# Ten loads of x and of the weights issued from ScalarE's queue in place of SyncE's

## The diff under test

Ten loads (Wq, Wv, Wo, Wk, and six chunks of x) go from SyncE's program, where each followed the stores of one pair, to ScalarE's queue, at ten places between its evictions and carries. Sizes, tiles, semaphores and the two waits ahead of Wv and Wo stay. SyncE keeps the condition, the first two chunks of x, Wt, the path stores, the masks and the output.

```diff
-                def load_after(h):
-
-                    if h == 0:
-                        sp.dma_start(wq_sb, w_rows(wq)).then_inc(s_wq, 16)
-                    elif h == 1:
-                        load_x(0, 2)
-                    elif h == 2:
-                        sp.wait_ge(s_bk, USE_WT + G)
-                        sp.dma_start(wstage, w_rows(wv)).then_inc(s_wv, 16)
-                    elif h == 3:
-                        load_x(0, 3)
-                    elif h == 4:
-                        load_x(1, 0)
-                    elif h == 5:
-                        sp.wait_ge(s_Up, 1)
-                        sp.dma_start(wq_sb, w_rows(wo)).then_inc(s_wo, 16)
-                    elif h == 6:
-                        sp.dma_start(wk_sb[:, :, :], w_rows(wk)).then_inc(s_wk, 16)
-                    elif h == 7:
-                        load_x(1, 1)
-                    elif h == 8:
-                        load_mask0()
-                    elif h == 9:
-                        load_x(1, 2)
-                    elif h == 10:
-                        load_x(1, 3)
-
                 for h in range(UNITS // PAIR):
                     store_path(PAIR * h)
                     store_path(PAIR * h + 1)
-                    load_after(h)
+                    if h == 8:
+                        load_mask0()
...
+                def load_x(b, c):
+                    act.dma_start(xn[:, b * NT + c * TPC:b * NT + (c + 1) * TPC, :],
+                                  x_t[b, :, c * TPC:(c + 1) * TPC, :]).then_inc(s_xin[b * NC + c], 16)
+
+                def load_wq():
+                    act.dma_start(wq_sb, w_rows(wq)).then_inc(s_wq, 16)
+
+                def load_wv():
+                    act.wait_ge(s_bk, USE_WT + G)
+                    act.dma_start(wstage, w_rows(wv)).then_inc(s_wv, 16)
+
+                def load_wo():
+                    act.wait_ge(s_Up, 1)
+                    act.dma_start(wq_sb, w_rows(wo)).then_inc(s_wo, 16)
+
+                def load_wk():
+                    act.dma_start(wk_sb[:, :, :], w_rows(wk)).then_inc(s_wk, 16)
...
                 pair_evict(2)
+                load_wq()
                 pair_evict(3)
                 weight_evict(wtT, USE_WT)
+                load_x(0, 2)
                 carry(0)
                 weight_evict(wqT, USE_WQ)
+                load_wv()
                 pair_evict(4)
                 carry(1)
                 A_evict(0, 0)
                 back_evict(0, 0)
+                load_x(0, 3)
                 pair_evict(5)
                 carry(2)
                 weight_evict(wvT, USE_WV)
+                load_x(1, 0)
                 carry(3)
                 pair_evict(6)
+                load_wo()
                 A_evict(0, 1)
                 back_evict(0, 1)
                 carry(4)
+                load_wk()
                 pair_evict(7)
                 carry(5)
+                load_x(1, 1)
                 pair_evict(8)
                 A_evict(0, 2)
                 back_evict(0, 2)
                 weight_evict(woT, USE_WO)
                 pair_evict(9)
+                load_x(1, 2)
                 pair_evict(10)
+                load_x(1, 3)
                 pair_evict(11)
```

## The program it belongs to

```python
# x [2, 2048, 512], t = cond [2, 512], mask [2048, 2048] bool, W* [512, 512], 16 heads of e = 32, all fp32
def spikes(inputs, initial_state):                  # serial over 2048 rows
    rates = relu(inputs) * 0.001
    def step(voltage, rate_t):
        for _ in range(4):
            voltage = voltage + rate_t
            spikes = floor(voltage)
            voltage = voltage - spikes
        return voltage, spikes
    return scan(step, initial_state, rates) / 0.001
def attention(x, t, mask, Wq, Wk, Wv, Wt, Wo):
    q, k, v = heads(x @ Wq.T), heads(x @ Wk.T), heads(x @ Wv.T)
    tp = heads(t @ Wt.T)
    a = einsum('bhe,bhse->bhs', tp, q)
    qmod = einsum('bhs,bhse->bhe', a, q)            # the same for every row of the output
    scores = where(mask, einsum('bhe,bhse->bhs', qmod, k) / sqrt(e), neg)
    return (softmax(scores) @ v).reshape(b, seq, d) @ Wo.T
x = x + spikes(x, cond)
return x + attention(x, cond, mask, Wq, Wk, Wv, Wt, Wo)
```

## The kernel as it stood

| | |
|---|---|
| time, median of 3 runs | 249.3 us (248.29 to 252.89) |
| the profiled execution: its own time | 250.68 us |
| its span in the profile | 249.0 us |
| VectorE (DVE) busy | 200.2 us, 80% |
| TensorE (PE) busy | 153.0 us, 61% |
| ScalarE (ACT) busy | 136.2 us, 55% |
| GpSimd (POOL) busy | 127.8 us, 51% |
| HBM read and written | 17.99 MB and 25.18 MB |
| median from issue to landing: path store 512.5 KB, x load 1 MB, gather of voltages | 3.7, 7.7, 3.5 us |

### Its profile

The page is one execution under the profiler, slowest core; times in us unless marked ns, Lnnn a source line. Parts: engine busy times, 40 slices in busy tenths (PEclk is TensorE's granted clock), DMA queues, the critical chain, the costliest instruction groups (busy, mean ns, idle before and its releaser), DMA issues.

```text
span 249.0 us, 3631 instructions
## 1 busy us (share of the span) xinstructions
PE 153.0 (61%) x1128; PEld 99.9 (40%) x1128; DVE 200.2 (80%) x484; ACT 136.2 (55%) x209; POOL 127.8 (51%) x123
## 2 busy tenths in 40 slices
PE   3678399815463148776684029735788779899300
PEld 2468298615342134554221026314465344236100
DVE  1978998979999889899899899999997589522820
ACT  3991766494879194795619278929744331022000
POOL 7257654544557435545357535464527199910520
PEclk9998555775559555879559657985557986999955
DMA  5995645454546657424646404041222885650394
GB/s 145 387 261 196 191 173 170 169 173 159 179 170 221 168 204 182 171 81 169 171 169 169 168 2 172 1 170 60 110 88 88 338 367 215 242 199 3 136 377 168
DMA packets 20311, 43.45 MB, mean 175 GB/s; under 512 B 3192, under 2 KB 5440, under 8 KB 19776
## 3 DMA queue, kind: packets, MB, share of 16 engines
q1 hardware_dynamic: 18240, 43.15, 49.5%
q0 software_dynamic: 2048, 0.04, 0.6%
HBM read 17.99 MB, written 25.18 MB: 173 GB/s over the span
## 4 chain that ended last, share of the span: by engine, by line
DVE 20%; issue 17%; DMA 17%; PE 15%; ACT 14%; POOL 10%; POOLq 1%; DVEq 0%; SPq 0%; ACTq 0%
POOL xn L543 10%; DVE arena L825 10%; DMA out_dram<-arena 8%; DMA picks<-out_dram,picks 7%; ACT arena L624 7%; PE pbk L247 6%; ACT arena L608 3%; PE pM L1321 3%; DVE arena L831 2%; DVE xT L938 2%; PE pin L247 2%; PE pY L265 2%; ACT xT L615 2%; DVE arena L842 1%; PE pAP L258 1%
## 5 line engine op out<-in xcount | busy, mean ns | idle before, releaser
L558 POOL DMA_INDIRECT rstar<-in_x_dram,goods x32 | 50.6, 1580 | 56.6 <-DVE goods L854 36.0
L624 ACT ACTIVATE arena<-arena 128x2056 uint8<-128x2056 f32 x24 | 46.1, 1919 | 31.8 <-DVE arena L928 30.4
L825 DVE TENSOR_TENSOR_SCAN arena<-arena,vend 128x1025 f32<-128x1025 f32 x24 | 56.4, 2352 | 4.4 <-issue 2.9
L566 POOL DMA_INDIRECT picks<-out_dram,picks x32 | 44.6, 1393 | 16.4 <-DMA out_dram<-arena 8.3
L247 PE MATMUL pbk<-ident,xT 128*128 128x128 f32 x192 | 39.9, 364 | 12.1 <-ACT wvT L593 6.5
L247 PEld LDWEIGHTS pbk<-ident,xT 128*128 128x128 f32 x192 | 31.1, 191 | 20.5 <-ACT wvT L593 6.7
L608 ACT ACTIVATE arena<-pin 128x1024 f32<-128x1024 f32 x32 | 33.4, 1044 | 5.3 <-PE pin L247 5.3
L543 POOL TENSOR_TENSOR xn<-xn,arena 128x512 f32<-128x512 f32 x21 | 25.6, 1254 | 19.6 <-ACT arena L708 14.1
L247 PE MATMUL pin<-ident,xn 128*128 128x128 f32 x128 | 25.8, 357 | 12.0 <-ACT xT L615 9.5
L247 PEld LDWEIGHTS pin<-ident,xn 128*128 128x128 f32 x128 | 19.4, 182 | 20.0 <-issue 12.4
L825 DVE TENSOR_TENSOR_SCAN arena<-arena,vinit 128x1025 f32<-128x1025 f32 x8 | 18.8, 2350 | 5.6 <-ACT arena L608 4.2
(11 more groups left out here) (147 smaller groups left out, 208.8 us busy)
## 6 DMA issues: line engine op xcount, KB each, us to landing
out_dram<-arena SPq DMA_DIRECT2D x32, 512.5 KB, 3.7
xn<-in_x_dram SPq DMA_DIRECT2D x7, 1024.0 KB, 7.7
arena<-in_mask_SxS_bk_dram SPq DMA_DIRECT2D x4, 1024.0 KB, 9.5
out_dram<-xn SPq DMA_DIRECT2D x4, 1024.0 KB, 4.3
out_dram<-xn SPq DMA_DIRECT2D x7, 512.0 KB, 4.9
xn<-in_x_dram SPq DMA_DIRECT2D x4, 256.0 KB, 3.9
xT<-in_L_cond_Wt_dram SPq DMA_DIRECT2D x1, 1024.0 KB, 9.0
xT<-in_L_cond_Wq_dram SPq DMA_DIRECT2D x1, 1024.0 KB, 7.9
```

Of the source, the lines that this page charges most:

```text
L558: nc.gpsimd.indirect_dma_start(xstar[:, u:u + 1], None, x_flat, bass.IndirectOffsetOnAxis(ap=place[:, u:u + 1], axis=0), element_offset=ch ...
L566: nc.gpsimd.indirect_dma_start(vprev[:, u % PAIR:u % PAIR + 1], None, out_flat[0:path_start(u) + P * PROW, :], bass.IndirectOffsetOnAxis(a ...
L624: nc.scalar.activation(spilt, rest_of(u).unsqueeze(2).to_broadcast([P, CHUNK + 2, SUB]), ACT.Copy, accum_out=vend[:, u // G, u % G:u % G + ...
L825: nc.vector.tensor_tensor_scan(path[:, u % 2, 1:PATH], scan_of(u), scan_of(u), begin, ALU.add, ALU.add).then_inc(s_path, 1)
```

## On the chip

Slower: a run takes 2.6% more time than it did.

| | before | after |
|---|---|---|
| median of 10 runs each | 250.47 us | 258.87 us |
| lowest to highest | 247.9 to 254.69 us | 254.97 to 259.81 us |
| after / before | | 1.0262, 95% interval 1.0187 to 1.0338 |
| span of the profiled execution | 249.0 us | 256.0 us |
| VectorE busy | 200.2 us, 80% | 200.0 us, 78% |

The account below looks back on a forecast made before the run. It took the VectorE chain of sixteen pairs, closed through stores and gathers, to bound the kernel, not the loads. 249.3 - 1.7 + 1.2 + 0.8 + 0.5 = 250.1 us, 8 times in 10 between 246.5 and 254.

Parts of the forecast that it names:

- the loads themselves bound nothing: In the loop, VectorE waits only 5.4 us for gathered voltages; loads matter only by colliding with short transfers and by ScalarE's issue cost.
- x(0,2), moved from 23.50 us to about 20 us: This load lands on the first gather of the chain (3.11 us), VectorE idle behind it; up to 3 us, put at 1.2.
- no store stands behind a load in one queue any more: On SyncE's queue, stores no longer follow loads; listed among the gains, though the loop showed little of that.
- The burst of the last two x loads: Loads of 2 MB at 106 and 109 us may hold a store by 0.5 us.
- The gains: Gathers of 6.27 and 5.96 us behind the Wo and last x loads speed up; 1 to 2 us back, 1.7 summed.
- the way named to a faster kernel: Reordered transfers free the gathers in all pairs, VectorE's 5.4 us of waits vanish, ending near 245 us; over 2% faster: 0.14.
- The issues on ScalarE: Ten issues cost 4.3 us, mostly within ScalarE's waiting; two at 106 and 109 us between back-to-back evictions cost 0.8 us.
- within 2%: The whole kernel's time stays within 2% of the kernel before, chance 0.66; slower by over 2%: 0.2.

## Looking back

### Why the prediction was wrong

The main cause. The loop is a chain of short transfers (a store of 512.5 KB, then a gather of one value per row) between scans on VectorE, one for each of 32 units taken in pairs. The ten loads of 1 MB cost little where they stood, each just behind the two stores of a pair. The change let ScalarE's program decide the moment, and that put several loads ahead of a store or under a gather that VectorE needs next. With all ten loads left on ScalarE's queue, but each held until the scans of its pair had ended, the kernel took 248.76 us beside 248.61 us for the kernel before (ratio 0.9991, 0.9953 to 1.0028), where the changed kernel takes 1.0262 times as long. So the whole 2.6% is the moment of issue, and the queue itself costs nothing that can be measured. (x(b,c) below is chunk c of batch entry b; Wo is a weight.)

Point by point:

- That the loads themselves bound nothing and can only collide with the loop's transfers: right, and it is the mechanism. VectorE's wait for the gathered voltages rose from 5.4 to 14.5 us, at the same busy time (200.2 and 200.0 us).
- That x(0,2), moved from 23.50 us to about 20 us, would meet the first gather of the chain: right in place and moment (issued at 19.73 us), wrong in size. "Up to 3 us" was seen and then priced at 1.2 us. The gather took 6.75 us instead of 3.11, and the scan of unit 4 started 3.7 us later. The 3 us were near the truth by luck: they were read from two gathers of about 6 us behind a load, but 2 us of what these took over 3.11 us was GpSimd's issue (2.96 us in place of 1.00), and about 1 us is left for the load, 5.3 us ahead. A load 0.4 us ahead added 3.6 us. With only this load held back until its pair's second store, that scan started at 28.98 us, as before (29.02 us); with only this load moved ahead on SyncE's own queue it was 4.2 us late. Nothing in the profile spoke for less than the full price: VectorE was idle ahead of that operation already (0.18 us), so there was no slack to take any of it up.
- The second step was missed altogether; the sum had no term for it. x(1,0) moved by only 2 us, from 60.57 us to 62.73 us in a kernel 3.7 us late, yet from 0.4 us behind the store of unit 9 to 1.1 us ahead of it. The store then took about 8 us (an estimate; 7.75 us, read directly, in the kernel with only x(0,2) held back, where x(1,0) was as far ahead), its gather came late and met the Wo load, and the scan of unit 12 fell behind by a further 4.6 us. With x(1,0) alone held until that store went out this step was gone, while x(0,3), now 0.3 us ahead of another store, cost 2 us. The prediction looked at the moved loads by their distance in time and not by their order against the stores; it even counted as a gain that no store stands behind a load in one queue any more.
- The burst of the last two x loads was priced at 0.5 us, for a store. What the trace has there is a gather issued at 106.92 us that took 6.00 us, with the load of x(1,2) going out under it at 109.53 us: VectorE waited 1.70 us for it, and the scan of unit 18 fell behind by 1.7 us, of which 0.9 us had been gained just before. With all ten loads held back this step is gone; no run moved this load alone, so that it is the cause is likely and not shown.
- The gains, 1.7 us from two slow gathers, one under the Wo load and one under the last x load: about right in size. VectorE's waits for them, 0.90 us at 83.47 us and 0.58 us at 139.95 us, are gone, and the scans catch up by 0.9 and 0.6 us there. But the Wo load went under the gather of the pair before, where it is part of the second step. A third gain of 0.9 us was not foreseen: a wait of 0.91 us at 102.20 us, for a gathered value of x, is gone, and the third step takes it back.
- That VectorE's 5.4 us of waits might all vanish, the way named to a faster kernel: not so. 3.73 us of them were one wait at 195.35 us, for the last gather of the loop, long after the last load; in the changed kernel it was still 3.09 us.
- The issues on ScalarE, 0.8 us on the chain: nothing. They took 0.37 to 0.42 us each on the sequencer, and the evictions of pairs 9 to 11 start at the same distances as before (0.92, 0.47, 0.91, 0.47 us), with two of these issues among them.
- The range (246.5 to 254 us) and the 0.66 for "within 2%" came from that sum and miss the measured 258.87 us with it. By the changed kernel's scans the change in the loop is 3.7 + 4.6 + 1.7 - 0.9 - 0.9 - 0.6 = 7.6 us in place of the 0.8 us of the sum, and 7.6 us is what the last scan is late by.

The Trainium skill, page "DMA: Bandwidth & Descriptors", section "Issuing engines are not separate DMA queues", says that transfers started by ScalarE, SyncE or GpSimd run on the same 16 DMA engines and interleave, and that starting them from several engines saves only the sequencer's time. The runs here agree on both halves: nothing gained or lost by the queue (0.9991), and a gather of GpSimd slowed by a load of ScalarE (6.75 us) as by one of SyncE (7.51 us).

What stays open: how the second step divides between the late store and the Wo load under its gather. The Wo load, with x(1,0) held back, made no step; Wo held back alone wasn't tried. The try to rebuild the second step on SyncE's queue held two later stores by mistake, so for that step one queue is shown only to slow the store (7.12 us). And with only x(0,2) and x(1,0) held back the trace showed no loss, while five timed runs from 247.89 to 259.31 us gave a ratio of 1.0122 (1.0015 to 1.023); too few to tell whether a loss is left and, if so, which of the other loads makes it.

### What to carry to other kernels

Where a loop waits for short transfers, write down for each large load which store and which gather it goes out ahead of. Keep it from going out ahead of a store, and from under a gather that the waiting engine has no slack for. Here a load that went from 0.4 us behind a store to 1.1 us ahead of it began a loss of 4.6 us, and one moved 4 us, to just ahead of a gather with no slack, cost 3.7 us. Moving these loads to another engine's queue changed nothing by itself, but it gave up the order that one program had kept; where it is done, hold each load on the event that its old place stood for. Price a collision in full where the waiting engine is already idle ahead of the transfer's result.

### What the runs showed of the hardware

A load in ScalarE's program can go out ahead of evictions that stand before it. Wo is written behind the four evictions of pair 6, and was issued at 69.23 us while the carry before them was running; those four started from 70.87 to 73.15 us. A semaphore wait ahead of the load fixed its moment: with one, x(0,2) went out at 23.20 us, as the scan that it waited for ended, in place of 19.73. The Trainium skill, page "Advanced Engine Details and Errata", section "Engine Queue Depths", gives ScalarE on this chip a queue of 8 instructions; the five instructions that had not started at 69.23 us (the end of the carry and the four evictions) fit in it.

A gather that GpSimd begins to issue while VectorE is in one of the scans ends its issue 0.8 us behind the end of that scan. In the kernel before, a scan ran from 76.92 to 79.27 us, and the issue from 77.12 to 80.08 us. In all eight traces every gather begun 0.06 us or more into a scan ended so, with 0.8 to 1.0 us; those begun outside one took at most 1.5 us to issue. No run moved a scan to test it.

A gather of 128 single values took 2.1 to 2.2 us from the end of its issue to its landing where the last load of 1 MB had been issued 7.1 to 7.8 us ahead of it (the gather near 20 us in three traces). With such a load 5.0 to 5.9 us ahead it took 2.5 to 3.9 us (seven gathers), and with one 0.4 to 1.5 us ahead 5.3 to 6.5 us (four gathers), whichever queue the load was on.

A store of 512.5 KB, median 3.7 us, took 7.1 to 7.8 us with such a load issued 0.3 to 1.1 us ahead of it (7.12 us in one queue, 7.57 and 7.75 us in two). Where the load went out in the same instant or up to 0.4 us behind, the stores on the chains took 4.5 to 5.0 us (4.56 and 5.02 us for two in the same instant, 4.88 us for one 0.4 us ahead of its load). So about a us in the order of issue was worth about 3 us here.
